# Work between attention layers by tiles of 128 tokens, in a four-layer transformer kernel

### What does this kernel compute?

```python
def _L0(x, context, ...):                      # causal self + context keys, 16 heads of 8
    qkv = (_ln(x, g1, be1) @ w_qkv + b_qkv).reshape(b, t, 3, h, dh)
    ckv = (context @ w_ckv + b_ckv).reshape(b, s, 2, h, dh)
    scores = einsum('bthd,bshd->bhts', q, concat([k_self, k_ctx])) * scale   # masked above the diagonal
    x = x + (softmax(scores) @ concat([v_self, v_ctx])).reshape(b, t, d)
    hdn = gelu(_ln(_ln(x, g2, be2), gf, bf) @ w1 + b1)
    return x + (hdn @ w2 + b2)

def _L1(x, context, ...):                      # 16 heads of 8
    x = attention(ln32(x, ln1), ln32(x, ln1), Wq1, Wkv1, Wo1, bo1) + x
    x = attention(ln32(x, ln2), context, Wq2, Wkv2, Wo2, bo2) + x
    return geglu_ff(ln32(x, ln3), Wff1, bff1, Wff2, bff2) + x   # lin * gate * sigmoid(1.702 * gate)

def _L2(x, y, ...):                            # one head of 128
    x = layernorm(attention_block(x, x, m) + x, g_d, b_d)
    x = layernorm(attention_block(x, y, c) + x, g_d, b_d)
    return layernorm(gelu(gelu(x @ f0_w + f0_b) @ f1_w + f1_b) + x, g_d, b_d)

def _L3(left, right, Wq, Wk, Wv):              # one head of 128
    return softmax((left @ Wq) @ (right @ Wk).T * d**-0.5) @ (right @ Wv) + left

x: (4, 512, 128) f32; ctx_1024: (4, 154, 128) f32, the context of every layer
```

### Which lines change?

- Norms, transposes, feed-forward blocks, output projections, biases and the one-head layers become jobs of one 128-token tile instead of one 256-token half (or the core's 256 tokens). Q, K and V of the multi-head layers still run by halves and wait for both tiles. The gate's last product is one instruction over 512 elements a partition instead of four of 256. The hidden and linear blocks and the one-head scores take one rotating bank (`R`) a tile instead of a bank pair (`A`, `B`).
- The picks use 32 rows of a term at a time (`tile_position`), so that the 0/1 matrices are smaller; VectorE builds them instead of GpSimd and ScalarE. ScalarE casts the middle term of three operands. The last cross query is picked too, instead of going through DRAM.
- The planner adds nothing for the first half, models ScalarE's table loads, and itself counts the unused products: where it foresees over 0.8 us without work on TensorE ahead of a job that claims a bank, it puts them there, into that job's bank. The hand-written tables go.
- The late weight loads wait for four of the early loads; the store is two, one a tile.

The diff, cut:

```diff
-PICKED = (("q", 0, 0), ("k", 0, 0), ("kc", 0), ("k", 1, 1))
+PICKED = (("q", 0, 0), ("k", 0, 0), ("kc", 0), ("k", 1, 1), ("q", 2, 1))
+CAST_BY_ACT = (("q", 0, 0), ("k", 0, 0), ("kc", 0))
...
+FILLER = 0.22
+FILLED_SHARE = 0.8
+TABLE_STAY = 3.0
+TABLE_OF = {"ST": "exp", "gate": "exp", "hid": "gelu"}
...
-def first_half_chain(job):
...
-FIRST_HALF_AHEAD = 4.0
...
-    def norm(k, hf, src, affine):
-        add(("stats", k, hf), None, [dve(P, 2), dve(10, 2), ("DVE", 0.3), ("POOL", 0.71 + SEM_HOP)], [src])
-        add(("hat", k, hf), None, [dve_sb(P, 4 if affine else 2), ("DVE", SEM_HOP if affine else 0.0)], [("stats", k, hf)])
-        return ("hat", k, hf)
+    def norm(k, t, src, affine=True):
+        add(("stats", k, t), None, [("DVE", 0.74), ("POOL", 0.56 + SEM_HOP)], [src])
+        add(("hat", k, t), None, [dve_sb(P, 2 if affine else 1), ("DVE", SEM_HOP)], [("stats", k, t)])
+        return ("hat", k, t)
...
+            add(("mid", *key), None, ([act(n)] if key in CAST_BY_ACT else [dve_sb(n)]) + [dve_sb(n), ("DVE", SEM_HOP)], [key])
...
-    add(("selz",), None, [("POOL", 2.8)], [])
-    add(("sels",), None, [act(256, 7)], [("selz",)])
-    for key, time, after in ((("k", CAUSAL, 1), 0.9, None), (("k", SELF, 0), 0.9, ("nm", 0)), (("kc", 1), 0.6, ("nm", 0))):
+    add(("v_ones",), None, [("DVE", 1.8)], [("hat", 0, TPH - 1)])
+    add(("sels",), None, [("DVE", 2.0)], [])
...
+        for t in tiles_of(hf):
+            add(("att", t), None, [dve(P)], outs[CAUSAL])
+            norm(1, t, ("att", t))
+            norm(2, t, ("hat", 1, t), False)
+            add(("bias", "b2", t), None, [pool(P)], [("hat", 2, t)])
+            add(("turn", 2, t), "R", [mm(P, 0.55), act(P, 1, 2)], [("hat", 2, t)])
+            add(("hid", t), "R", [mm(P, 4), act(P, 4, 1)], [("turn", 2, t)])
+            add(("ffn", 0, t), "R", [mm(D, 4), dve(P)], [("hid", t), ("bias", "b2", t)])
+            add(("bias", "bo1", t), None, [pool(P)], [("ffn", 0, t)])
+            norm(3, t, ("ffn", 0, t), False)
...
+            add(("lin", t), "R", [mm(P, 4), act(P, 4, 1)], [("turn", 5, t), ("gate", t - 2) if t > 1 else None])
+            add(("gate", t), "AB", [mm(P, 4), act(P, 2, 1), act(P, 2, 1), dve(P, 4), dve_sb(FC * P), ("DVE", SEM_HOP)],
+                [("turn", 5, t), ("lin", t)])
+            add(("ffn", 1, t), "R", [mm(D, 4), dve(P)], [("gate", t), ("bias", "bff2", t)])
+            add(("turn", 7, t), "R", [mm(P, 0.55), act(P)], [("ffn", 1, t)])
+            add(("kd", t), "R", [mm(P), act(P)], [("turn", 7, t)])
+            add(("vd", t), "R", [mm(P), dve(P)], [("turn", 7, t), ("kd", t)])
...
+            add(("Sd", a, t), "R", [mm(n), dve(n), act(n, 1, 1), ("ACT", 0.1)], [("qd", a, t)] + keys)
+            add(("pt", a, t), "R", [mm(P, 5 if a == "m" else 2.5, False), act(512 if a == "m" else 256)], [("Sd", a, t)])
+            add(("pv", a, t), "R", [mm(D, 4 if a == "m" else 2), dve_sb(P), ("DVE", 0.1 + SEM_HOP)], [("pt", a, t)])
+            if a == "d":
+                add(("store", t), None, [("SP", 0.1)], [("pv", a, t)])
+                continue
...
-    rank = {(j, i): r + FIRST_HALF_AHEAD * first_half_chain(j) for (j, i), r in rank.items()}
+    rank = {(j, i): r + AHEAD.get(group_of(j), 0.0) for (j, i), r in rank.items()}
...
+        if e == "PE" and unit:
+            gap = start - max(clock[e], free[unit])
+            if gap > 0.8:
+                fillers[j] = int(FILLED_SHARE * (gap - 0.2) / FILLER)
...
+            table = TABLE_OF[j[0]]
...
-            for t in range(TPH):
-                mm = pe.transpose(ps[:, t * P:(t + 1) * P], src[:, t, :], ident[:, :])
-            mm.then_inc(fills(job), 1)
+            pe.transpose(ps[:, 0:P], src[:, t, :], ident[:, :]).then_inc(fills(job), 1)
...
+            r = slice(KB * g, KB * g + KB)
             for i in range(2):
                 for term in range(3):
-                    mm = pe.matmul(ps[:, i * n:(i + 1) * n], picks[0 if key[0] == "q" else 1][:, term, 2 * g + i, :],
-                                   parts[:, o, term, 0:n], start=(term == 0), stop=(term == 2))
+                    mm = pe.matmul(ps[:, i * n:(i + 1) * n], picks[r, 0 if key[0] == "q" else 1, term, i, :],
+                                   parts[r, o, term, 0:n], start=(term == 0), stop=(term == 2),
+                                   tile_position=(KB * g, 0))
...
-        KEPT_BUSY = {("turn", 8, 0): 11, ("turn", 9, 0): 11, ("turn", 10, 0): 8, ("pv", "m"): 1, ("pt", "c"): 2,
-                     ("pv", "c"): 1, ("Sd", "c"): 1, ("pt", "d"): 2, ("pv", "d"): 1, ("Sd", "d"): 1, ("qd", "c"): 1,
-                     ("qd", "d"): 1, ("h1",): 1, ("h2",): 1}
-        BUSY_BETWEEN_LAYERS = {("turn", 2, 1): 22, ("ffn", 0, 1): 3}
...
+        def pe_keep_busy(pe, job):
+            ps = claim(pe, job)[:, 0:4 * P].rearrange("p (a t) -> p a t", t=P)
+            for _ in range(FILLERS[job]):
+                pe.matmul(ps, identb[:, :], identb[:, :].unsqueeze(1).to_broadcast([P, 4, P]), start=True, stop=True)
         def pe_job(pe, job):
             what = job[0]
-            if job in KEPT_BUSY:
-                pe_keep_busy(pe, KEPT_BUSY[job], ROUNDS)
-            if job in BUSY_BETWEEN_LAYERS:
-                pe_keep_busy(pe, BUSY_BETWEEN_LAYERS[job], rounds_summed_before(job))
+            if job in FILLERS and job in turn:
+                pe_keep_busy(pe, job)
...
-            elif what == "sels":
-                act.wait_ge(consts, 5)
-                act.wait_ge(picks_cleared, 2)
-                src = identb.rearrange("p (h r) -> p h r", r=DH)
-                for side, slots in enumerate((Q_SLOTS, K_SLOTS)):
-                    rows_of = picks[side].rearrange("p k pr (par m) -> p k (pr par) m", par=2)
-                    for term in range(3):
-                        for k in slots[term]:
-                            i = act.copy(rows_of[:, term, :, NEG + k:NEG + k + KR - TERMS + 1:TERMS], src)
-                i.then_inc(picks_set, 1)
...
+            elif what == "mid":
+                o = op_no[job[1:]]
+                m = S if job[1] == "kc" else HT
+                await_taken(act, job[1:])
+                act.copy(parts[:, o, 1, 0:m], raw[:, o, 0:m]).then_inc(mid_ready[o], 1)
...
+            elif what == "sels":
+                dve.memset(picks[:], 0.0).then_inc(picks_begun, 1)
+                dve.wait_ge(consts, 5)
+                with nc.allow_low_precision("one of the four terms is 1, the others are 0"):
+                    dve.tensor_reduce(ident32[:, :], identb.rearrange("p (b m) -> p m b", m=KB), AX.X, ALU.max)\
+                       .then_inc(picks_begun, 1)
+                dve.wait_ge(picks_begun, 2)
+                src = ident32.rearrange("p (i par r) -> p i par r", i=2, r=DH)
+                for side, slots in enumerate((Q_SLOTS, K_SLOTS)):
+                    rows_of = picks[:, side].rearrange("p k i (par m) -> p k i par m", par=2)
+                    for term in range(3):
+                        for k in slots[term]:
+                            i = dve.tensor_copy(rows_of[:, term, :, :, NEG + k:NEG + k + KR - TERMS + 1:TERMS], src)
+                i.then_inc(picks_set, 1)
...
+                for m in range(FC):
+                    if m % (FC // 2) == 0:
+                        dve.wait_ge(tanh_ready, FC * (nth[("ACT", job)] - 1) + m + FC // 2)
+                    dve.scalar_tensor_tensor(out=lin_s[:, t % 2, m, :], in0=gate_cols(ps, m),
+                                             scalar=colv("L1_xattn_bff1", FC + m), in1=lin_s[:, t % 2, m, :],
+                                             op0=ALU.add, op1=ALU.mult).then_inc(gated, 1)
+                dve.wait_ge(gated, FC * n)
+                dve.sem_inc(freed[turn[job][0]], 1)
+                dve.scalar_tensor_tensor(out=hidden(t), in0=hidden(t), scalar=1.0, in1=lin_s[:, t % 2],
+                                         op0=ALU.add, op1=ALU.mult).then_inc(hidden_ready, 1)
...
-                pool.tensor_tensor(rs[:, hf, :], ve[:, hf, :], nhalf[:, :], ALU.pow).then_inc(rstd_ready, 1)
+                pool.tensor_tensor(rs[:, t:t + 1], ve[:, t:t + 1], nhalf[:, 0:1], ALU.pow).then_inc(rstd_ready, 1)
...
-            elif what == "selz":
-                for b in picks_f:
-                    pool.memset(b, 0.0).then_inc(picks_cleared, 1)
...
+                for there in (w_loaded[0], w_loaded[1], mask_loaded, bc_loaded[0]):
+                    sp.wait_ge(there, 16)
...
+                sp.dma_start(out[t * P:(t + 1) * P, :], to[:, t, :]).then_inc(stored, 16)
```

More of the change, by code:

```diff
@@ L142, with group_of @@
 MODE_SWITCH = 0.1
+TABLE_LOAD = 1.28
+FILLER = 0.22
+FILLED_SHARE = 0.8
+TABLE_STAY = 3.0
+TABLE_OF = {"ST": "exp", "gate": "exp", "hid": "gelu"}
 STAY = 2.0
 def small_tiles(job):
-    return job[0] in ("PV", "nm", "vc") or job[0] == "ST" and job[2] == "B"
-def first_half_chain(job):
+    return job[0] in ("PV", "nm", "vc", "sel") or job[0] == "ST" and job[2] == "B"
+AHEAD = {
+}
+def group_of(job):
     what = job[0]
```

(128 more changed lines are left out.)

501 lines of the change are left out of this document (204 added, 297 removed).

### What did one profiled run look like?

The page is one execution under the profiler, slowest core; times in us unless marked ns, Lnnn a source line. Parts: engine busy times, 40 slices in busy tenths (PEclk is TensorE's granted clock), DMA queues, the critical chain, the costliest instruction groups (busy, mean ns, idle before and its releaser), DMA issues.

```text
span 300.6 us, 6193 instructions; the slowest of 8 cores (298.6 to 300.6 us)
## 1 busy us (share of the span) xinstructions
PE 248.6 (83%) x2203; PEld 139.7 (46%) x2203; DVE 173.9 (58%) x492; ACT 168.7 (56%) x289; POOL 52.2 (17%) x123
## 2 busy tenths in 40 slices
PE   0788999999967987697999999987788876859575
PEld 0456675455444534463444444443243565625133
DVE  5578676979922463868688773275362455352431
ACT  5643766566788616034777778868458543403222
POOL 8304233301110111101011020023021200020100
PEclk9999999999999997867999999999979999986879
DMA  6930052110000060012000001201200000000000
GB/s 150 319 120 2 28 152 43 26 34 2 3 0 2 21 181 11 0 52 55 0 3 2 0 2 30 77 2 53 55 0 2 1 2 0 0 0 2 0 0 17
DMA packets 14242, 10.91 MB, mean 36 GB/s; under 512 B 2381, under 2 KB 13831, under 8 KB 14087
## 3 DMA queue, kind: packets, MB, share of 16 engines
q1 hardware_dynamic: 13591, 9.99, 11.9%
q10 hardware_dynamic: 624, 0.54, 0.7%
HBM read 7.41 MB, written 3.12 MB: 35 GB/s over the span
## 4 chain that ended last, share of the span: by engine, by line
PE 59%; DVE 14%; ACT 13%; issue 9%; POOL 2%; ACTq 1%; POOLq 0%; DVEq 0%
PE psum L865 10%; PE psum L835 9%; PE psum L797 6%; DVE mx L1372 5%; PE psum L765 3%; PE psum L877 3%; ACT E L1185 2%; PE psum L895 2%; PE psum L1020 2%; PE psum L733 2%; ACT q_stack L1173 2%; PE psum L861 2%; PE psum L814 2%; PE psum L718 2%; DVE st L1319 2%
## 5 line engine op out<-in xcount | busy, mean ns | idle before, releaser
L1372 DVE TENSOR_REDUCE mx<-psum 128x2 f32<-128x308 f32 (+5 forms) x176 | 94.1, 583 | 24.8 <-PE psum L793 10.0
L1185 ACT ACTIVATE E<-psum 128x1024 f32<-128x1024 f32 (+1 forms) x72 | 70.3, 977 | 32.4 <-PE psum L835 21.0
L1173 ACT COPY q_stack<-psum 2x512 bf16<-2x512 bf16 x48 | 27.5, 572 | 17.7 <-PE psum L814 16.9
L835 PE MATMUL psum<-q_stack,k_stack 114*128 114x256 bf16 (+1 forms) x224 | 35.7, 270 | 0.7 <-ACT hid L1203 0.7
L865 PE MATMUL psum<-E,v_self 128*9 128x256 f32 (+1 forms) x448 | 33.1, 366 | 0.9 <-ACT acc_s L1193 0.6
L797 PE MATMUL psum<-k_stack,q_stack 114*128 114x512 bf16 (+3 forms) x96 | 28.2, 328 | 1.6 <-ACT q_stack L1163 0.3
L1623 POOL TENSOR_SCALAR nm<-mx 128x8 bf16<-128x8 f32 x24 | 5.8, 243 | 128.1 <-DVE mx L1372 78.0
L835 PEld LDWEIGHTS psum<-q_stack,k_stack 114*128 114x128 bf16 x224 | 20.9, 99 | 9.0 <-issue 3.7
L1484 DVE RECIPROCAL rden<-psum 128x8 f32<-128x8 f32 x24 | 4.9, 205 | 27.2 <-PE psum L1020 27.1
L977 PE MATMUL psum<-identb 128*128 128x512 bf16 x68 | 20.3, 427 | 0.0
L1611 POOL TENSOR_TENSOR rs<-ve,nhalf 128x2 f32<-128x2 f32 x17 | 12.1, 712 | 45.3 <-DVE ve L1326 45.3
(11 more groups left out here) (183 smaller groups left out, 428.1 us busy)
## 6 DMA issues: line engine op xcount, KB each, us to landing
q_stack<-q_scratch SPq DMA_DIRECT2D x10, 192.0 KB, 3.3
wset<-in_weights SPq DMA_DIRECT2D x1, 1664.0 KB, 15.1
bc<-in_bc SPq DMA_DIRECT2D x1, 960.0 KB, 11.3
q_scratch<-parts SPq DMA_DIRECT2D x5, 192.0 KB, 2.1
wset<-in_weights SPq DMA_DIRECT2D x1, 832.0 KB, 9.1
k_stack<-k_scratch SPq DMA_DIRECT2D x4, 192.0 KB, 4.1
q_scratch<-parts SPq DMA_DIRECT2D x5, 128.0 KB, 1.9
k_scratch<-parts SPq DMA_DIRECT2D x2, 192.0 KB, 3.0
```

Of the source, the lines that this page charges most:

```text
L835: mm = pe.matmul(ps[:, j * HT:j * HT + HT - q0], k, q, start=True, stop=not masked)
L1173: i = act.copy(q_stack[r:r + NEG, HALVES * a + hf, 4 * g + r // TILE_ROWS:4 * g + 4:2, :], ps.bitcast(BF16)[r:r + NEG, 0:2 * HT].rearrange ...
L1185: r = act.activation(e[:, :, 0:m], ps.rearrange("p (j t) -> p j t", j=4)[:, :, 0:m], ACT.Exp)
L1372: dve.tensor_reduce(o, src, AX.X, ALU.max).then_inc(frees(job), 1)
```

### How fast was the old version?

| | before |
|---|---|
| median of 3 runs | 305.85 us (304.89 to 325.55) |
| profiled execution: time; span of its slowest core | 302.48 us; 300.6 us |
| TensorE (PE) busy | 248.6 us, 83% of the span |
| VectorE (DVE), ScalarE (ACT), GpSimd (POOL) busy | 173.9, 168.7, 52.2 us |
| chain that ended last | PE 59%, DVE 14%, ACT 13%, issue 9%, POOL 2% |
| granted TensorE clock, mean of the 8 cores | 0.947 to 0.953 |

### Did it help?

Change in run time: +1.8%.

| | before | after |
|---|---|---|
| median of the comparison | 305.52 us | 310.74 us (310.03 to 312.0, 4 runs) |
| ratio | 1 | 1.0182, 95% interval 1.0137 to 1.0228 |
| mean granted TensorE clock by core | 0.947 to 0.953 | 0.886 to 0.921 |
| profiled span of the slowest core | 300.6 us | 308.9 us |

The account below looks back on a forecast made before the run. TensorE nearly always busy in attention rounds, chains of short steps between layers and behind the last round; savings of 8, 4, 4, 1 and 1 us, less 2 given back, make 16 us: 290 us expected, from 279 to 301.

Parts of the forecast that it names:

- The last 42 us: One-head layers to the end: norms save 3.5 us, products, copies and maxima by tiles about 4.5, together 8 us.
- the last output projection, norm and feed-forward: The last wo, norm, feed-forward and transpose, 18 us long, were to lose 4 us.
- the last query: At the switch to the cross layer, a query no longer going through DRAM was to save 1 us.
- A norm goes from about 2.4 to 1.7 us: By tiles each norm shortens so; five of them in the one-head layers were to save 3.5 us.
- The gap between layers 0 and 1: Between layers 0 and 1, 4 us were to go, of 7.8 us idle and slow clock.
- The start: ScalarE's copies into the 0/1 matrices (2.87 us for the first six) go, giving 1 us, as loads come next.
- a way to 311 us: Lost lead, missed planner costs, unused products ahead of real work, gap clock near 0.81; slower by over 2%: chance 0.06.

### Why was the prediction wrong?

The main cause of the measured 1.8% is that the picks (products with 0/1 matrices that stack the operands) read 32 rows of the array instead of 128, and TensorE's clock is then lower, 1.2 GHz, for longer. Shown both ways: with this edit alone the kernel before took 307.75 us against 305.33 (ratio 1.0131), and with it undone in the new kernel, and the matrices built as before, that took 306.06 us instead of 310.74 (ratio 1.0034 instead of 1.0182). A pick keeps its columns and its number, and the forecast gave its rows no term at all. That was the failed step that turned a level time into a slower one. Time at the half clock went from 31 to 64 us a core, and back to 32 with the picks undone.

The Trainium skill, "TensorE: Matmul & The Clock Gate", section "What's actually happening", says that the array's clock is set by how busy it has been and takes two values, 1.2 and 2.4 GHz. The traces agree on the two values: every record is 1.0 or 0.5. The busy time that the profile prints does not tell the two kernels apart in that way: from 16 to 22 us the kernel before with picks by 32 rows was busy for 5.25 of 6.00 us at half speed, and with picks by 128 rows for 4.72 us, nearly all at full speed. Why rows count is not shown. Nor do such picks lower the clock everywhere: with the first half's lead (the 4 us that the planner adds to the rank of its chain) put back in the new kernel, the stage of cross-attention held the full clock with the same 24 picks by 32 rows in it.

The second question is why, with the picks on 128 rows, the kernel was level with the one before and not 16 us faster. Point by point:

- The last 42 us were to lose 8, and the last output projection, norm and feed-forward 4. The stage behind the last round of cross-attention went from 65.6 to 58.3 us, and to 56.7 with the picks on 128 rows. The direction was right. From the maxima of the second tile's first one-head scores to the end it took 42.1 us before and 35.1 with picks on 128 rows, 7.0 of the 8, some of it from the clock (14.5 us at half before, 7.3 then). The part ahead of these maxima lost 2.4 us of the 4:

```profile
258.50 0.69 DVE L1543 TENSOR_REDUCE nmx<-psum 128x1 f32<-128x512 f32 x1 [0.17 <-PE psum L924]
```

```profile
265.59 0.69 DVE L1545 TENSOR_REDUCE nmx<-psum 128x1 f32<-128x512 f32 x1 [0.17 <-PE psum L957]
```

  But those 2.4 us had only moved into the stage of cross-attention ahead of it, which then took 39.2 us and not 36.8. It now holds 29 feed-forward products of the first half (4.0 us busy) and the 24 picks of the last query (3.1 us), which was to save 1 us by not going through DRAM. Cross stage and end together gained 0.3 us, and 6.5 with picks on 128 rows, where 13 were forecast.
- "A norm goes from about 2.4 to 1.7 us" was the mis-sized step: it gained nothing. It followed one tile, but VectorE does both, one after the other, and had one bn_stats a tile already. Two back to back took 0.49 us, one by itself 0.28. Behind layer 0's last round VectorE's timeline of the kernel before, and that of the new kernel with picks on 128 rows, from the reciprocal of the last sum to the second norm's result:

```profile
107.50 0.21 DVE L1484 RECIPROCAL rden<-psum 128x8 f32<-128x8 f32 x1 [0.78 <-PE psum L1020]
...
112.85 0.60 DVE L1336 TENSOR_SCALAR tm<-xb,mv,rs 128x128 f32<-128x128 f32 x2 [0.80 <-POOL rs L1611]
```

```profile
111.89 0.21 DVE L1496 RECIPROCAL rden<-psum 128x8 f32<-128x8 f32 x1 [0.65 <-PE psum L1027]
...
116.77 0.35 DVE L1352 TENSOR_SCALAR tm<-xb,mv,rs 128x128 f32<-128x128 f32 x1
...
117.37 0.47 DVE L1352 TENSOR_SCALAR tm<-xb,mv,rs 128x128 f32<-128x128 f32 x1
```

  Both tiles are done after 5.95 us in the one and 5.95 us in the other (113.45 less 107.50, and 117.84 less 111.89). The first tile is only 0.7 us ahead, and Q and K wait for both. In the one-head layers, where five norms were to save 3.5 us, it is the same. Two norms in a row there, from the first bn_stats to the last result, again of both kernels:

```profile
277.52 0.49 DVE L1319 BATCH_NORM_STATS2 st<-to 128x6 f32<-128x128 f32 x2
...
281.92 0.61 DVE L1355 SCALAR_TENSOR_TENSOR xo<-t,rs,bc 128x128 f32<-128x128 f32 x2 [0.39 <-POOL rs L1611]
```

```profile
280.64 0.28 DVE L1339 BATCH_NORM_STATS2 st<-to 128x6 f32<-128x128 f32 x1
...
285.38 0.35 DVE L1367 SCALAR_TENSOR_TENSOR xo<-tail,rs,bc 128x128 f32<-128x128 f32 x1
```

  They took 5.0 us before and 5.1 by tiles. What the last 42 us did gain came from the other steps and the clock.
- The gap between layers 0 and 1 was to lose 4 us. It grew by 3.0, with 26 us at the half clock instead of 11. Where that fell to 6 us (picks on 128 rows, and the planner's load times and first dependencies put back) it took 42.4 us against 43.1, still far from 4 us less. The norm chain, as long as before, is a part of it; the rest is not shown.
- The start was to gain 1 us. The first attention round's sum ends 4.4 us later (45.4 us against 41.0), and the 8th round's, the last of layer 0, 3.2. The picks' rows alone made the first 1.8 us later when put into the kernel before. With the picks on 128 rows the first sum is still 5.8 us late, though ScalarE's copies are back too; what makes it so is not settled. It is not the planned unused products, as without them it was 6.9 us late. Putting back the planner's first dependencies moved the 8th sum by 1.1 us only.
- Self-attention was given no term. Its seven rounds took 2.1 us more at full clock, with picks on 32 rows as on 128, with TensorE busy for 47.9 of 49.4 us against 46.2 of 47.5. Part of that is 1.0 us of planned unused products; the rest was not tried.
- The forecast had named a way to 311 us: the first half loses its lead in the planner's ranking, the planner's costs miss, and unused products stand in front of real work while the clock stays low. 310.74 was measured, and the agreement is luck in the main. The clock did stay low, but for the picks' rows, which it does not name. The unused products did not stand in the way on balance, since without them the kernel with picks on 128 rows took 311.26 us and not 306.06. The lost lead was no loss there: given back on top of those picks it brought 310.53 us, and given back in the new kernel as it was 307.9, which is not clear of 310.74. The planner's costs had a share: with its old load times and first dependencies the kernel with picks on 128 rows took 3.4 us less.

What the new kernel has beyond its picks is worth something: with picks on 128 rows and the planner's first jobs as before it took 302.68 us, 1.1% less than the kernel before (ratio 0.9893, 0.9841 to 0.9945). ScalarE's casts, the later weight loads and the store in two parts were not tried alone.

### What carries over to other kernels?

Where products are made smaller in rows at equal columns, read the granted clock right behind them, and not only their duration: smaller matrices, meant to save copies, cost more here in the clock of the products that follow (2.4 us of 305 by the rows alone). Before halving a step into two tiles, ask whether the engine between them does both anyway; then the chain to the second tile is the same, and only what waits for the first one gains. And a new order has to be judged stage by stage at equal clock, as here the same change of rank gave 2.8 us less in one version, which is not clear of noise, and 4.5 us more in the other.

### What did the runs show of the hardware?

- With products of the same columns and number on 32 rows instead of 128, all 8 cores of the kernel before ran at the half clock from 18 to at least 24 us. With 128 rows all of them had reached the full clock by 17.4 us. The 256-column product behind them then took 0.22 us to the next start instead of 0.11.
- It is no rule for every place: 24 such products on 32 rows stood in a stage with 12 us at the half clock, and, in another order of the same work, in one with 0.4 us.
- The clock records leave out the half clock with which an execution begins, and with it that stretch on the six cores that had not left it: the windows printed 1.00 while products ran at half speed. The Trainium skill, "TensorE: Matmul & The Clock Gate", section "Seeing it yourself", warns that these records have been seen to be unreliable on trn2; this case agrees. The distance between the starts of two known products is the better witness.
- One execution prices the clock by itself: of two cores with the same instructions, the one with 22 us more at the half clock took 5.8 us longer, 0.27 us for each. Undoing the picks, which also changes who builds the matrices, took away 32 us at the half clock and 4.7 us of time, 0.15 us for each.
